# Splitting the fourth inner chunk of the expert down product as well, for late units of four row blocks

## The diff under test

NS, the number of split inner chunks, becomes 4 for late units of four blocks and stays 3 for smaller late ones and 2 for the first eight. In the changed units ScalarE makes the high part of the first two chunks and VectorE that of the last two; before, ScalarE made that of the first and VectorE that of the second and third. The last down product is then one of split operands, and the fourth up bank of the next unit waits for the split as well. The split tiles of w2 and of the inner activations are four chunks wide instead of three for all experts, and the thresholds for what lies over the streaming buffers follow the new places.

```diff
-NS = [2] * NEAR + [3] * (S - NEAR)
-NS_MAX = 3
+NS = [2] * NEAR + [4 if x[3] == max(GROUPS) else 3 for x in SEQ[NEAR:]]
+NS_MAX = 4
+HIGHS = [0] * 2 + [2] * (NEAR - 2) + [n - 2 for n in NS[NEAR:]]
+HIGHS_BY = [sum(HIGHS[:s]) for s in range(S + 1)]
+COPIES = [1] * 2 + [0] * (NEAR - 2) + [2] * (S - NEAR)
+COPIES_BY = [sum(COPIES[:s]) for s in range(S + 1)]
...
-        RAW_PAST = [0, 11, 22, 33]
-        SPLIT_PAST = [7, 18, 29, 40]
-        NAT_PAST = 29
+        RAW_PAST = [0, 12, 24, 36]
+        SPLIT_PAST = [8, 20, 32, 40]
+        NAT_PAST = 33
...
-                    if f < (2 if s < NEAR else 1) and s >= 2:
+                    if f < HIGHS[s]:
                         nc.scalar.activation(hh[s % HR][:, f, 0:n], ps_1[f][:, 0:n], ACT.Relu,
                                              bias=wgt[:, o:o + 1]).then_inc(hh_ready, 1)
...
-                        dve.wait_ge(hh_ready, (s - 1) * 2)
+                        dve.wait_ge(hh_ready, HIGHS_BY[s + 1])
...
-                    if f == 0:
-                        dve.wait_ge(hh_ready, (NEAR - 2) * 2 + (s - NEAR + 1))
+                    if f < HIGHS[s]:
+                        dve.wait_ge(hh_ready, HIGHS_BY[s] + (f + 1))
                     else:
                         nc.vector.tensor_copy(hh[i][:, f, 0:n], ps_1[f][:, 0:n]).then_inc(hh_copied, 1)
-                        dve.wait_ge(hh_copied, 2 + (s - NEAR) * (NS_MAX - 1) + f)
+                        dve.wait_ge(hh_copied, COPIES_BY[s] + (f - HIGHS[s] + 1))
...
-                    nc.tensor.matmul(o, w2l[i][:, f, :], hi, start=False, stop=False)
+                    last = nc.tensor.matmul(o, w2l[i][:, f, :], hi, start=False, stop=(f == FC - 1))
                 for f in range(NS[s], FC):
                     last = nc.tensor.matmul(o, w2r[i][:, f, :], hr[b][:, f, 0:n], start=False, stop=(f == FC - 1))
```

## The computation

```python
x = x + relu(adj @ (item_feat @ W_item.T + b_item) + layernorm(x) @ W_user.T + b_user)   # adj 10000 x 10000, x 10000 x 128
t = layernorm(x)
probs = softmax(t @ gate_w + gate_b); idx = argmax(probs); prb = max(probs)              # 8 experts
pos = number of earlier tokens with the same idx; kept = pos < C                         # C = 1563
buf[idx, pos] = t  (kept tokens)
hmid = relu(buf @ w1 + b1)          # per expert 128 -> 512
ybuf = hmid @ w2 + b2               # per expert 512 -> 128
x = x + ybuf[idx, pos] * prb * kept
```

## Where the time went without the edit

| | us |
|---|---|
| time, median of 3 runs (lowest to highest) | 1342.94 (1341.77 to 1343.71) |
| the profiled execution: own time, span in the trace | 1341.3, 1339.5 |
| TensorE busy over the span | 1319.6 (99%) |
| VectorE, ScalarE, GpSimd busy over the span | 1239.0, 1035.6, 241.2 |
| from 1200 to 1300 us: TensorE, VectorE, ScalarE busy | 99.5, 82.4, 71.9 |
| granted clock of TensorE, mean | 0.998 |

### One profiled run, no edit

How to read it: one execution, slowest core, us unless ns; L and a number is a source line. 1 busy time by engine, 2 the same in 40 slices (tenths; PEclk the granted TensorE clock), 3 DMA queues, 4 the chain that set the end, 5 groups by cost and what they waited for, 6 DMA issues and landing times. The chain is left out here.

```text
span 1339.5 us, 19633 instructions
## 1 busy us (share of the span) xinstructions
PE 1319.6 (99%) x6226; PEld 1087.4 (81%) x6226; DVE 1239.0 (92%) x2265; ACT 1035.6 (77%) x1312; POOL 241.2 (18%) x198
## 2 busy tenths in 40 slices
PE   8999999999999999999999999999999999999997
PEld 7888888888788888887888888888888787788887
DVE  7999999999999999999999999999999999867886
ACT  6777878788787887878878787787877777777775
POOL 0000120202102011020201102012020120266666
PEclk9999999999999999999999999999999999999999
DMA  9999999999999999999999999999999999685561
GB/s 364 368 361 376 403 360 391 374 367 401 371 390 368 373 400 366 401 370 366 392 368 392 364 378 389 365 393 362 387 384 361 400 368 389 189 225 161 165 175 35
DMA packets 175107, 462.45 MB, mean 345 GB/s; under 512 B 27333, under 2 KB 65913, under 8 KB 175004
## 3 DMA queue, kind: packets, MB, share of 16 engines
q1 hardware_dynamic: 161180, 449.32, 90.0%
q0 software_dynamic: 13824, 11.88, 3.0%
HBM read 434.48 MB, written 31.52 MB: 348 GB/s over the span
## 5 line engine op out<-in xcount | busy, mean ns | idle before, releaser
L488 ACT ACTIVATE a_hi<-raw 128x1000 fp32r<-128x1000 f32 x779 | 795.7, 1038 | 205.3 <-PE acc L1047 114.3
L684 DVE TENSOR_TENSOR a_lo<-raw,a_hi 128x1000 fp32r<-128x1000 f32 x779 | 896.4, 1195 | 28.0 <-ACT a_hi L488 22.8
L1045 PE MATMUL acc<-a_hi,h_hi 128*128 128x500 f32 x1560 | 627.3, 402 | 2.9 <-DVE a_lo L684 2.6
L1046 PE MATMUL acc<-a_lo,h_hi 128*128 128x500 f32 x1560 | 610.3, 391 | 0.0
L1047 PE MATMUL acc<-a_hi,h_lo 128*128 128x500 f32 x1560 | 605.6, 388 | 0.0
L1045 PEld LDWEIGHTS acc<-a_hi,h_hi 128*128 128x128 f32 x1560 | 294.2, 189 | 84.2 <-DVE a_lo L684 21.7
L1047 PEld LDWEIGHTS acc<-a_hi,h_lo 128*128 128x128 f32 x1560 | 293.9, 188 | 60.3
L1046 PEld LDWEIGHTS acc<-a_lo,h_hi 128*128 128x128 f32 x1560 | 293.5, 188 | 57.1 <-issue 4.4
L1215 POOL DMA_INDIRECT slots<-pay,slot_i x80 | 134.2, 1678 | 940.4 <-DVE slot_i L810 863.5
L1234 POOL DMA_INDIRECT out<-nat_b x64 | 60.2, 941 | 29.0 <-issue 14.8
L602 ACT ACTIVATE yt<-downs,wgt 128x448 f32<-128x448 f32 (+2 forms) x36 | 19.9, 553 | 44.9 <-PE downs L1165 33.5
(11 more groups left out here) (139 smaller groups left out, 1057.1 us busy)
## 6 DMA issues: line engine op xcount, KB each, us to landing
raw<-adj_main SPq DMA_DIRECT2D x780, 500.0 KB, 7.1
xt<-x_t SPq DMA_DIRECT2D x20, 250.0 KB, 6.9
early<-item_t SPq DMA_DIRECT2D x19, 256.0 KB, 6.0
y_all<-yt SPq DMA_DIRECT2D x21, 224.0 KB, 3.2
xin<-x_in SPq DMA_DIRECT2D x20, 224.0 KB
out<-pay SPq DMA_DIRECT2D x20, 224.0 KB
nat_a<-slots SPq DMA_DIRECT2D x16, 225.8 KB, 3.2
nat_b<-slots SPq DMA_DIRECT2D x16, 225.8 KB, 5.5
```

The costliest lines, as they stand in the source:

```text
L488: nc.scalar.activation(a_hi[n % SPLIT][:], raw[n % RAW][:], ACT.Copy).then_inc(hi_ready, 1)
L684: nc.vector.tensor_tensor(a_lo[n % SPLIT][:], raw[n % RAW][:], a_hi[n % SPLIT][:].bitcast(f32), ALU.subtract).then_inc(lo_ready, 1)
L1045: nc.tensor.matmul(acc[par], wh, hi, start=(t == 0), stop=False)
L1046: nc.tensor.matmul(acc[par], wh, lo, start=False, stop=False)
```

## Measured

Change in run time: +0.19%.

The changed kernel takes 1345.59 us (median of 17 runs, 1342.76 to 1348.26), the kernel before 1342.94 in as many: a ratio of 1.0019, 95% interval 1.0012 to 1.0027, that is 1.6 to 3.6 us more. The profiled execution took 1347.86 us, its span is 1346.0 us; in this one execution streaming also ran 2.4 us later up to the 37th chunk of the last unit.

What follows compares the result with a forecast made beforehand. TensorE was taken to set the pace in late units of four blocks. From 1342.9 us, 2.4 saved on split products and 3.1 added for the page stall gave 1343.6 us, range 1340.6 to 1346.2.

Steps and rivals of the forecast that it cites:

- The saving per unit, 0.14 us: Late units of four blocks: three split products (0.61 us) replace one full-precision product (0.75); 2.4 us saved over 17 units.
- The stand ahead of the first serving transposes, 3.1 us: Last streaming unit: pages queue behind the fourth expert's weights; the second lands near 1157.1, TensorE wants it at 1154.16.
- VectorE, for which nothing was charged: Late units of four blocks: one more VectorE subtraction each, charged nothing because VectorE has room, if little.
- The strongest way to the slower side: VectorE's longer split holds back the next up products, so no saving arrives, while the page stall stands: 1346.0 us.

## Review

### Why the prediction was right in its outcome, and where its terms were wrong

The forecast was 1343.6 us, in a range from 1340.6 to 1346.2, most likely no clear difference; measured were 1345.6 and a ratio of 1.0019 (1.0012 to 1.0027), near the upper end. That the time fell inside the range owes something to luck: two terms were wrong to the same side, by 1.6 and about 2.2 us in the trace, and the medians moved by 2.65 us where 0.7 was forecast. **The main cause of the loss is the load order at the end of streaming: the first row pages wait behind the fourth expert's weights, whose threshold rose from 33 chunks to 36, and TensorE stands for 2.7 us and then runs at a low clock. With that threshold alone raised in the kernel before, the median went to 1347.74 us from 1342.26 (ratio over all executions 1.0029, 1.0017 to 1.0041); with the pages put ahead of the weights in the changed kernel, it came down to 1341.72 (0.9994 of the kernel before, 0.9985 to 1.0003).**

- *The saving per unit, 0.14 us.* Right. The full-precision product of 448 columns held TensorE for 0.75 us, the three split ones for 0.61, and an undisturbed late unit takes 5.70 us in place of 5.85. The Trainium skill (FP8 and Floating Point Precision, TensorE Precision Notes) counts four passes for true FP32, H·H, H·L, L·H and L·L; the trace agrees: 0.75 us is about four of the split products' 0.20, and the three that the kernel makes by itself leave out the last.
- *The stand ahead of the first serving transposes, 3.1 us.* Right in mechanism and nearly in size: 2.69 us idle, and 2.85 more from the 37th chunk to the transposes. The pages' own conditions had been met earlier: with the pages put first they were issued 1.81 us ahead of the 37th chunk (counted from 1; it starts when the 36 that the weights wait for are done), held until then by the landing of the last scattered rows. In the changed kernel they were issued 2.24 us behind its start, because a load with a later condition stood ahead of them on the same engine. The Trainium skill says, of loads issued by GpSimd, that a DMA engine does not wait for semaphores, and that the issuing sequencer does, before it dispatches (DMA: Bandwidth & Descriptors, Anatomy of one DMA — SWDGE (gpsimd) path). SyncE's trace agrees: the pages were issued only behind the weights (1155.25 and 1153.20), though their own conditions had been met.
- *A term that was missing: the clock.* From the first transposes to unit 1 TensorE took 7.97 us instead of 6.37. Behind the stand the products of 500 columns start 0.41 us apart instead of 0.23; the granted clock is 0.64 from 1159 to 1163, so part of this stretch ran at 1.2 GHz instead of 2.4. Ahead of it TensorE had stood for 2.69 us. So the stand cost 1.6 us more than its length, 2.85 + 1.60 = 4.45 in all; with the threshold alone raised, 4.49. The Trainium skill (TensorE: Matmul & The Clock Gate, Back-to-back issue gap) puts the gap of isolated products at N/1.2 ns on the low clock and N/2.4 + 2.5 on the high one, by estimate 417 and 211 ns for 500 columns; the trace has 410 to 420 and about 226.
- *VectorE, for which nothing was charged.* This step failed. In the 17 late units of four blocks 17 times 0.145 us, 2.5, should have come in; the trace shows 0.72. Of that, 0.49 is a longer wait for pages in serving unit 26 in the trace of before, so what the split gave is about 0.2. The rest went in five units: 0.65, 0.31, 0.37, 0.63 and 0.28 us in units 9, 20, 24, 28 and 30, 2.24 in sum, each worked out as the unit's time after less its time before, plus 0.145 where a product was saved. VectorE had gone from 82.4 to 89.2 us of 100 (80.7 with the threshold alone raised, where the units stand at nearly the same times). Averaged, that leaves room; but behind a split of the next expert's weights (two subtractions of 512 columns, 1.20 us from 1264.02 to the next instruction in the trace after; the second took 0.55 us for 384 columns before and takes 0.69 now, as the tile of w2 is wider) it is late with the fourth chunk, and the next unit's up product writes into just that bank. So it is in units 20, 24 and 28; in unit 9 the transposes of the results wait for VectorE's additions behind the split (0.47 us idle), and in unit 30 for ScalarE's write of a result (0.27 us), where what held ScalarE was not found. With the pages first and one copy per unit moved to ScalarE (VectorE 83.2, ScalarE 87.4 of 100) the losses of units 20, 24 and 30 were gone, and the late units took 134.73 us against 136.99 before and 136.32 with the pages first and the copies on VectorE; of that last difference of 1.59, 0.54 is a wait for pages in unit 26. That kernel, with the pages first, took 1340.53 us (0.9986, 0.9977 to 0.9995): the only one here that is faster than before by its interval.
- *The strongest way to the slower side*, the saving held back by VectorE while the stand remains, 1346.0 us, is in the main what came about, and deserved more weight than it had. That its figure is so near the measured 1345.6 is in part chance: it too had no term for the clock.

What stays open: the stretches of the one trace, without the waits for the last pages, add up to about 4.45 - 0.2 = 4.2 us, while the interval of the measured ratio gives 1.6 to 3.6. The waits of units 6 and 26 for the last rows' pages differ from trace to trace (in unit 6 0.19 us before, 1.16 after, and 0.57 to 1.52 in the other three kernels), and so does the end behind the last unit's first product (12.63 us before, 12.11 after, 13.19 with the pages first). Nor need the stand and the low clock come in every execution. Each execution's mean granted clock is on record: of the changed kernel's 17, the six at 0.998 average 1343.9 us and the eleven from 0.995 to 0.997 average 1346.4; with the threshold alone raised it is 1344.7 for three and 1348.0 for five; in the kernel before, 1341.8 (0.998 and above) and 1342.9, and with the pages first, where the trace has no stand, 1342.0 and 1341.7. The traces of the two kernels with the stand are both of the kind at 0.997. This fits a stand that the low clock follows in some executions and not in others, but no trace of the other kind shows it. Unit 28 lost nothing with the pages first, though the copies were still on VectorE; a longer wait for pages stood ahead of it there, in unit 26 (0.69 us idle), and whether that let VectorE catch up was not tested. Unit 9's loss did not go away with the copy on ScalarE (6.05 us against 5.63 before): the wait for VectorE's additions was still there, 0.33 us.

### What to carry to other kernels

When a tile grows, read which thresholds of early loads move with it, and in what order one engine issues them: a load with a late condition delays all behind it, and the first consumer of any of them sets the price. A stand of TensorE of 2.7 us was charged again in the clock here, so look at the pitch of the products behind it, not at the idle time alone. Before giving a second engine more work per unit because its busy share leaves room, look at the unit in which its extra duties fall, and at which bank it then holds.

### What was not expected of the hardware

A stand of 2.69 us (2.71 with the threshold alone raised) was followed by a lower granted clock, 0.64 and 0.57 from 1159 to 1163 us in the two traces, and cost 1.60 and 1.63 us beyond itself.
